# The last four tiles of a fused attention and FFN kernel: scaled u by TensorE instead of ScalarE and VectorE, gamma and beta of the last block from another buffer

**Profile.** The page is one execution under the profiler, slowest core; times in us unless marked ns, Lnnn a source line. Parts: engine busy times, 40 slices in busy tenths (PEclk is TensorE's granted clock), DMA queues, the critical chain, the costliest instruction groups (busy, mean ns, idle before and its releaser), DMA issues.

```text
span 3152.4 us, 56065 instructions; the slowest of 8 cores (3123.1 to 3152.4 us)
## 1 busy us (share of the span) xinstructions
PE 2959.7 (94%) x21030; PEld 2007.0 (64%) x21030; DVE 2038.0 (65%) x3202; ACT 1088.5 (35%) x1763; POOL 413.3 (13%) x780
## 2 busy tenths in 40 slices
PE   3799999999898999999999999989999999999992
PEld 3688888744344444444444444478888888888881
DVE  7788888734466431444554444467667698888877
ACT  4677787554461100222232223201211112222313
POOL 0111111200000111111111111111111111111110
PEclk7899999999998999999999999999999999999995
DMA  7899999999896789788888999789999986988884
GB/s 224 137 160 160 159 157 163 146 127 159 216 247 115 127 135 158 133 142 136 145 149 139 146 151 152 142 248 222 236 239 245 221 287 195 249 231 258 246 257 190
DMA packets 163349, 579.23 MB, mean 184 GB/s; under 512 B 19425, under 2 KB 45825, under 8 KB 155394
## 3 DMA queue, kind: packets, MB, share of 16 engines
q0 software_dynamic: 101760, 414.34, 70.9%
q1 hardware_dynamic: 53258, 149.03, 14.6%
q10 hardware_dynamic: 8064, 12.28, 2.2%
HBM read 764.41 MB, written 141.57 MB: 287 GB/s over the span
## 4 chain that ended last, share of the span: by engine, by line
PE 79%; DMA 12%; DVE 5%; issue 2%; ACT 1%; SPq 0%; DVEq 0%; ACTq 0%; POOL 0%; POOLq 0%
PE ps L802 29%; PE ps L1041 22%; PE ps L903 16%; PE ps L968 3%; DMA pool<-downw 3%; PE ps L1012 2%; DMA pool<-xpad 2%; DMA pool<-downbf 1%; DMA pool<-projw 1%; PE ps L734 1%; DMA downbf<-pool 1%; DMA moesp<-pool 1%; DMA pool<-moesp 1%; PE ps L791 1%; PE ps L722 1%
## 5 line engine op out<-in xcount | busy, mean ns | idle before, releaser
L1041 PE MATMUL ps<-pool 128*128 128x256 bf16 x8960 | 990.2, 274 | 37.3 <-DVE pool L1740 37.3
L1041 PEld LDWEIGHTS ps<-pool 128*128 128x128 bf16 x8960 | 877.7, 98 | 149.8 <-issue 44.8
L802 PE MATMUL ps<-pool 128*128 128x512 bf16 x4368 | 943.8, 379 | 1.1 <-DVE pool L1611 0.8
L802 PEld LDWEIGHTS ps<-pool 128*128 128x128 bf16 x4368 | 427.2, 98 | 516.7 <-issue 2.8
L903 PE MATMUL ps<-pool 128*128 128x256 bf16 x4608 | 504.8, 273 | 0.9 <-ACT pool L1103 0.9
L903 PEld LDWEIGHTS ps<-pool 128*128 128x128 bf16 x4608 | 451.6, 98 | 54.0 <-issue 1.0
L1734 DVE TENSOR_TENSOR pool<-pool 128x1024 bf16<-128x1024 bf16 x320 | 220.1, 688 | 111.8 <-PE ps L1041 90.5
L1245 ACT ACTIVATE pool<-ps 128x512 f32<-128x512 f32 x156 | 92.9, 597 | 540.1 <-PE ps L802 378.0
L1740 DVE TENSOR_TENSOR pool<-pool 128x1024 bf16<-128x1024 bf16 x320 | 218.8, 684 | 79.6 <-DMA downbf<-pool 79.3
L684 POOL DMA_DIRECT2D pool<-downbf x278 | 146.7, 528 | 740.4 <-PE ps L1041 683.0
L1250 ACT ACTIVATE ps<-ps 128x512 f32<-128x512 f32 x128 | 74.5, 582 | 292.3 <-DVE ps L1656 122.3
(11 more groups left out here) (234 smaller groups left out, 2931.3 us busy)
## 6 DMA issues: line engine op xcount, KB each, us to landing
pool<-downbf POOLq DMA_DIRECT2D x278, 512.0 KB, 8.2
pool<-wconv POOLq DMA_DIRECT2D x144, 512.0 KB, 10.7
pool<-upw POOLq DMA_DIRECT2D x128, 512.0 KB, 11.5
downbf<-downw POOLq DMA_DIRECT2D x118, 512.0 KB, 12.9
pool<-xpad SPq DMA_DIRECT2D x16, 2048.0 KB, 11.2
pool<-downw POOLq DMA_DIRECT2D x42, 512.0 KB, 15.4
downbf<-pool SPq DMA_DIRECT2D x42, 512.0 KB, 9.9
pool<-fc1w POOLq DMA_DIRECT2D x32, 512.0 KB, 10.2
```

The costliest lines, as they stand in the source:

```text
L802: it = te.matmul(pbf[pair_bank(j, i)], w[:, k * 128 : (k + 1) * 128], x[:, k * 512 : (k + 1) * 512], start=(k == 0), stop=(k == 15))
L1041: it = te.matmul(pbf[down_bank(f, i)][:, p * 256 : (p + 1) * 256], dfm7[:, 2 * gr + a, fi, p * 128 : (p + 1) * 128], b[:, a, bi], start=(g ...
```

**Starting point.**

| | before |
|---|---|
| median of 3 runs | 3152.02 us (3151.38 to 3445.52) |
| the profiled execution's own time | 3154.09 us |
| its span, slowest core (7) | 3152.4 us |
| spans of the cores | 3123.1 to 3152.4 us |
| busy PE / DVE / ACT | 94% / 65% / 35% of the span |
| last down matmul ends | 3080.2 us |
| first coefficient operation (L1848) | 3101.74 us |
| first broadcast matmul (L1063) | 3111.67 us |
| last VectorE pass ends, its store is issued | 3148.4 us |
| DVE L1940 and L1944, tail | 8 x 2.285 and 8 x 2.288 us |
| ACT L1364, one alone | 2.10 us |
| PE L1063 | 32 matmuls of 4 x 512 |
| store of one chunk, issue to landing | 3.9 us, 1 MB |

**Reference program.**

```python
x = L0_attn_inputs                      # (2, 4096, 4096) f32
x = x + _layernorm(_L0_attn_ref(_layernorm(x), ...))       # convolution, attention, projection
# second half; ffn of the normed x:
h = relu(hs @ up_w) ** 2
shared_out = h @ down_w
moe_out = (hs @ fc1_w @ expert_w) * sum(top2(hs @ gate_w))
routed_out = moe_out @ fc2_w
ffn = _layernorm(shared_out + routed_out, ln_gamma, ln_beta)    # eps 1e-5
x = x + _layernorm(ffn)                 # the second norm has no gamma or beta
```

**Modification.** Block 15 no longer loads `gbp`; its statistics read `gbf[1]`. In the last four tiles ScalarE writes no `wtail` of 2048 columns but two 128 x 128 bf16 diagonal matrices per tile, with c5's bf16 part and the rest of c5. TensorE adds u*c5 to the same PSUM banks by eight more matmuls of 128 x 512 per chunk (two diagonals, four column blocks). VectorE makes one pass per chunk: PSUM + c7 + x2. It also makes c5's two parts, two operations on 4 columns.

```diff
+    udiag = bB(E_W[0], 1024).rearrange("p (t h c) -> p t h c", t=4, h=2)
+    c5h = bB(E_CROW + 2112, 4)
+    c5l = bF(E_CROW + 2128, 4)
@@ pe_program, per chunk c (t = c // 2, pc = c % 2)
             for j in range(4):
                 cs = slice(pc * 2048 + j * 512, pc * 2048 + (j + 1) * 512)
-                it = te.matmul(pbf[4 * (c % 2) + j], crow[:, t * 128 : (t + 1) * 128], gb4[:, cs],
-                               start=True, stop=True)
+                te.matmul(pbf[4 * (c % 2) + j], crow[:, t * 128 : (t + 1) * 128], gb4[:, cs],
+                          start=True, stop=False)
+            for h in range(2):
+                if pc == 0:
+                    te.wait_ge(sem["tw"], 2 * t + h + 1)
+                if c == 0 and h == 0:
+                    te.wait_ge(sem["ut"], 32)
+                for j in range(4):
+                    it = te.matmul(pbf[4 * (c % 2) + j], udiag[:, t, h], utail[:, 4 * pc + j, t],
+                                   start=False, stop=(h == 1))
             it.then_inc(sem["tq"], 1)
@@ act_program, copies(f)
+            if f == 15:
+                return
             se.wait_ge(sem["gbc"], 32)
             se.wait_ge(sem["pd"], f)
@@ act_program, end
-        for c in range(8):
-            t, pc = c // 2, c % 2
-            if c >= 2:
-                se.wait_ge(sem["tb"], c - 1)
-            se.activation(wtail[c % 2].rearrange("p (f c) -> p f c", f=4), utail[:, 4 * pc : 4 * pc + 4, t], AF.Identity,
-                          bias=cf[7][:, t : t + 1], scale=cf[5][:, t : t + 1]).then_inc(sem["tw"], 1)
+        for t in range(4):
+            se.activation(udiag[:, t, 0], id_bf, AF.Identity, scale=cf[5][:, t : t + 1]).then_inc(sem["tw"], 1)
+            if t == 0:
+                se.wait_ge(sem["tb"], 2)
+            se.activation(udiag[:, t, 1], id_bf, AF.Identity, scale=c5l[:, t : t + 1]).then_inc(sem["tw"], 1)
@@ dve_program, post(f, n); all three reads of gbp become gb
+            gb = gbp if f < 15 else gbf[1]
...
                 if t == 0:
-                    ve.wait_ge(sem["gbs"], 32 * f + 32)
+                    if f < 15:
+                        ve.wait_ge(sem["gbs"], 32 * f + 32)
+                    else:
+                        ve.wait_ge(fg[1], 128)
@@ dve_program, end
         coefs_d(1)
+        ve.tensor_copy(c5h, cf[5]).then_inc(sem["tb"], 1)
+        ve.wait_ge(sem["tb"], 1)
+        ve.tensor_tensor(c5l, cf[5], c5h, ALU.subtract).then_inc(sem["tb"], 1)
...
-            ve.wait_ge(sem["tw"], c + 1)
-            ve.tensor_tensor(xc, xc, wtail[c % 2], ALU.add).then_inc(sem["tb"], 1)
             ve.wait_ge(sem["tq"], c + 1)
-            ve.wait_ge(sem["tb"], c + 1)
             b0 = 2048 * (c % 2)
-            ve.tensor_tensor(xc, xc, ps8[:, b0 : b0 + 2048], ALU.add).then_inc(sem["to"], 1)
+            ve.scalar_tensor_tensor(xc, ps8[:, b0 : b0 + 2048], cf[7][:, t : t + 1], xc, ALU.add, ALU.add).then_inc(
+                sem["to"], 1)
```

More of the change, by code:

```diff
@@ L393, in build @@
     x2f = [bF(o, D) for o in E_X2]
-    wtail = [bF(o, 2048) for o in E_W]
+    udiag = bB(E_W[0], 1024).rearrange("p (t h c) -> p t h c", t=4, h=2)
     crow = bB(E_CROW, 512, parts=4)
     ccol = bB(E_CROW + 2048, 16).rearrange("p (t s) -> p t s", t=4)
+    c5h = bB(E_CROW + 2112, 4)
+    c5l = bF(E_CROW + 2128, 4)
     part = bF(CO_STATS, 192).rearrange("p (s t f) -> p s t f", s=6, t=4)
@@ L1358, in act_program @@
         se.wait_ge(sem["cok"], 2)
-        se.wait_ge(sem["ut"], 32)
-        for c in range(8):
-            t, pc = c // 2, c % 2
-            if c >= 2:
-                se.wait_ge(sem["tb"], c - 1)
-            se.activation(wtail[c % 2].rearrange("p (f c) -> p f c", f=4), utail[:, 4 * pc : 4 * pc + 4, t], AF.Identity,
-                          bias=cf[7][:, t : t + 1], scale=cf[5][:, t : t + 1]).then_inc(sem["tw"], 1)
+        for t in range(4):
[3 more added lines that the diff above has]
+            se.activation(udiag[:, t, 1], id_bf, AF.Identity, scale=c5l[:, t : t + 1]).then_inc(sem["tw"], 1)
     def dve_program(ve):
@@ L1814, in post @@
                 ve.scalar_tensor_tensor(u_tile(f, t).rearrange("p (o c) -> p o c", o=2), ff_tile(t), 1.0,
-                                        gbp[:, 0].rearrange("p (o c) -> p o c", o=2), ALU.mult, ALU.mult,
+                                        gb[:, 0].rearrange("p (o c) -> p o c", o=2), ALU.mult, ALU.mult,
                                         accum_out=part[:, 2, t, fb : fb + 1]).then_inc(sem["du"], 1)
@@ L1821, in post @@
                     ve.wait_ge(sem["ds"], 7 * f + n - 12)
-                it = ve.scalar_tensor_tensor(junk, u_tile(f, t), 1.0, gbp[:, w], ALU.mult, ALU.mult,
+                it = ve.scalar_tensor_tensor(junk, u_tile(f, t), 1.0, gb[:, w], ALU.mult, ALU.mult,
                                              accum_out=part[:, 4 + w, t, fb : fb + 1])
```

**Outcome.** Change in run time: -0.4%.

The changed kernel takes 3141.28 us (median of 12 runs) against 3152.03 us before (12 runs). The ratio is 0.996, 95% interval 0.9951 to 0.9969, so it is faster by 10 to 15 us. The forecast was 3137 us, range 3131 to 3147.

What follows compares the result with a forecast made beforehand. The prediction took VectorE to set the end of the tail after the last down product. From 3152.0 us it took 5 for gamma's load and 11.4 for the chunks, and added 1.5 for stores: 3137 us, range 3131 to 3147.

Steps and rivals of the forecast that it cites:

- Gamma's load: Statistics of the last column block: without VectorE's 6.44 us wait, the reduction comes 5.6 us earlier, net 5 us saved.
- TensorE becomes the limit of a chunk: Tail chunks: VectorE keeps one of two 2.29 us passes, TensorE runs 12 matmuls without gaps; 11.4 us saved over eight chunks.
- How long the clock stays low: Start of the tail chunks: TensorE's clock rises about 3 us in, so about 4 us for the first nine matmuls.
- A matmul at either clock: TensorE in the tail chunks: 512 columns cost 0.216 us at full clock, so 87 matmuls take 18.8 us.
- The stores' allowance: End of the tail: stores must follow at 1 MB per 2.6 us, nearly full DMA, so 1.5 us is added.
- The way to the other side: Tail chunks: clock stays at 0.50, eight chunks cost TensorE 41 us, time ends near 3154 us; no separate chance given.

Runs made afterwards that it cites:

- run 6: Not a follow-up run: words of the Trainium skill's statement that the same kernel can run 6, 11 or 14 matmuls at the low clock.

**Why the prediction was right, and which term of it missed.**

The main cause of the gain: in this tail VectorE set the end, and the change took one wait and eight passes of 2.3 us off it. TensorE then paced the chunks instead, at 5.3 us each while its clock was low and 2.80 us at the full clock, where VectorE had needed 4.6. With only the load of gamma and beta changed the kernel took 3141.08 us against 3149.12 (ratio 0.9978); with only the chunks changed 3140.44 against 3148.94 (0.9983); both together give 0.996. On the slowest core the stretch from the last down matmul to the end fell from 70.8 us to 61.6: 5.5 us by the wait, 4.0 by the chunks, less 0.4 for two new small operations.

**Gamma's load: right.** The forecast was that the reduction of the statistics comes 5.6 us earlier, because ScalarE's sums, not VectorE's, would then end last. The reduction came at 14.6 us behind the last down matmul instead of 20.1, 5.5 us earlier, and the row at the reduction names ScalarE (1.10 us of waiting). The two new small operations were put at 0.55 us; the stretch from the reduction to the first broadcast matmul grew by 0.4 us (9.93 to 10.30).

**TensorE becomes the limit of a chunk: right.** VectorE's single pass takes 2.35 us and starts 0.45 us after the last one ended, released by TensorE each time.

**How long the clock stays low: mis-sized, and this is the step that failed.** The forecast took 4 us at 1.2 GHz, from one stretch of the down product on one core before, where the clock rose about 3 us in. Even such stretches differ: in the seven traced executions, the clock needed up to 6.0 us. On the slowest core it stayed at 1.2 GHz (granted clock 0.50) for 16.4 us of unbroken work, on the others for 4.4 to 10.4 us. That is about 37 of the 96 matmuls on the slowest core instead of nine; 28 more at 0.44 us instead of 0.233 are about 5.9 us. The price of the low clock was then measured: with TensorE kept busy ahead of the chunks by matmuls whose results nobody reads (23.6 of the 24.7 us of the gap), the clock was full from the first chunk, the 96 matmuls took 22.4 us on every core instead of 24.6 to 30.3, and the kernel ran at 0.9932 of the time before instead of 0.996.

What made the stretch long is the mixture of matmuls. The stretch that the forecast took as its model had only matmuls of 128 rows. A chunk has four matmuls of four rows and then eight of 128. In two executions of these chunks (the whole change, and the chunks alone) the sixteen cores rose after 4.4 to 6.0 us (eleven), 10.0 to 10.4 (four) and 16.4 (one), each time inside a run of 128-row matmuls or within 0.7 us behind its end; a core that missed a run rose with the next, 5.3 us later, or, once, with the one after that. With the four-row matmuls replaced by 128-row ones, gamma's and beta's terms left out, all eight cores rose within 6.0 us. With the same twelve matmuls reordered so that the 128-row ones come sixteen in a row, all within 7.2 us. So five of sixteen cores were late with the order of the change, none of sixteen with the two alternatives. And in about 300 stretches of 128-row matmuls alone, over all traced executions, none needed more than 6.0 us, core 7 of the changed kernel included (5.8 us in its down product). One execution of each kernel was traced; why one core misses its first run and another does not stays open.

The Trainium skill, "TensorE: Matmul & The Clock Gate", section "Part 1: The HAM clock gate", says that the same kernel can run 6, 11 or 14 matmuls at the low clock depending on when it starts. This case's traces agree that the number varies, here between the cores of one execution, and at 37 it went further.

**A matmul at either clock: a little low.** The forecast took 0.216 us at full clock, from the up product's rows, where all matmuls have 128 rows. The chunks took 2.80 us for twelve, 0.233 each, which is 1.6 us over 96. Within a run of one kind it was 0.216 here too; the rest comes at the changes between four-row and 128-row matmuls, about 0.10 us each. The Trainium skill, the same page, section "Wait — 56ns, not 53.3ns?", gives 426.7 ns cold and 215.7 ns warm for 512 columns from start to start. The up product agrees (943.8/4368 = 0.216 us); the mixed chunks run above both (5.32/12 = 0.443 us at 1.2 GHz, 0.233 at 2.4 GHz).

**The stores' allowance: not needed.** The forecast added 1.5 us for stores at 1 MB per 2.6 us. The stores did not fall behind: from the start of the last VectorE pass to the end of the span it is 6.3 us after (3136.49 to 3142.8) and 6.3 us before (3146.07 to 3152.4), and with the full clock from the first chunk on, where a store landed after 4.5 us (median) against 3.9, the core still ended 6.4 us behind the start of that pass. That the allowance of 1.5 us cancels the 1.6 us by which the matmuls were priced too low is luck.

The sum of the tail on the slowest core: forecast 5 + 11.4 - 1.5 = 14.9 us saved, measured 9.2, and the clock's 5.9 us are the difference. The traced core was the one with the longest low stretch, in the longest of eight executions. The other seven cores end 56.1 to 58.9 us behind their last down matmul; the five whose clock rose within 6.0 us stand at 56.1 to 56.7, which against 70.8 is a saving of 14.1 to 14.7. That fits the time of the whole kernel, whose median fell by 13.0 us (3151.7 to 3138.6) where 15 were forecast.

**The way to the other side did not occur, but it was near.** It was put as a clock that never rises, ending near 3154 us. One core of eight came through three chunks of that.

**What to carry to other kernels.**

Moving work from a busy VectorE to an idle TensorE is priced with the clock that TensorE has after its idleness, and the time until it rises is to be read on all cores, not from one stretch with other matmuls. Where TensorE is idle ahead of such a stage, keeping it busy on harmless data took another 8.0 us off the tail of the slowest core here, and 4.1 us off the mean of the cores (57.7 to 53.6 us). The load of gamma was issued in the tail, took over 10 us to land and held the statistics by 6.4 to 16.0 us, depending on the core; it could be left out because another buffer still held the same columns. It is worth a look which late loads fetch what a buffer holds already.

**What the runs showed of the hardware that was not expected.**

- Four-row and 128-row matmuls of 512 columns cost about the same at the low clock (0.44 to 0.45 us), but in alternation the clock rose later: up to 16.4 us into unbroken work, against 3.6 to 6.0 us with 128 rows throughout, and at most 6.0 us in the other stretches of 128-row matmuls.
- Alternating them also costs at full clock, about 0.10 us per change of kind. Four matmuls with four rows take 0.97 us to the next start (3125.13 to 3126.10) and eight with 128 rows 1.83 (3126.10 to 3127.93), where 0.216 each would be 0.86 and 1.73. Two chunks (24 matmuls) take 5.59 us with four changes of kind and 5.46 with two (3107.07 to 3112.53 in the reordered kernel). With 128 rows in all of them the chunks take 2.58 and 2.78 us in turn. The 2.58 is twelve at 0.215; behind the 2.78 the next matmul starts right after VectorE's pass over the same bank ends (3075.59 after 3075.44), so TensorE seems to wait for VectorE there, and that pair is no price of matmuls.
- An operation of 128 x 128 in bf16 on ScalarE takes 0.38 to 0.40 us, and the next starts 0.29 us later (3104.19, 3104.48, 3104.77); in the changed kernel TensorE waited for none of the eight diagonals.
